# Spectral filter in blocks of 8 positions, with two frequencies in each 128-partition tile

## The edit

`HB` goes from 16 to 8 and `NQ` from 32 to 64. A tile of 128 partitions now holds two frequencies with 64 rows each. A filter matmul contracts 64 rows: one frequency's, in the lower or the upper half of the array's rows. For each `s` all three passes of the lower half are issued, then all three of the upper half, each half into a bank of its own. Each bank is copied and subtracted by itself, as before. There are 64 tiles in place of 128 (each read from memory with 324 or 306 elements a partition in place of 306 or 272), 256 banks as before (288 or 272 columns), and 768 filter matmuls as before. A step's mixing covers 17 or 18 matrices with 256 columns, 840 matmuls in all. One `q` now has 12 filter matmuls and 12 to 15 mixing matmuls; before it had 6 and 3, with 3 more at the end of most steps. Loads of the spectra `x` go in one transfer a group in place of 16, into a ring of 4. The end of the stage keeps its 16 transposes and 16 products.

```diff
 FT = 16
-HB = 16
-NQ = 32
+HB = 8
+NQ = 64
...
-    two = np.eye(2)
-    from_re, from_im = np.concatenate([re, -im], 1), np.concatenate([im, re_b], 1)
-    t["filter_dft"] = np.stack([np.kron(two, from_re), np.kron(two, from_im)], 1)
-    t["segment_dft"] = np.concatenate([np.kron(np.eye(2), part_[:NQ]) for part_ in (re, im_p)], 1)
+    t["filter_dft"] = np.stack([np.concatenate([re, -im], 1), np.concatenate([im, re_b], 1)], 1)
+    t["segment_dft"] = np.concatenate([re[:NQ], im_p[:NQ]], 1)
     wt = np.where(q == 0, 1.0, 2.0)[:, None] / (2 * NQ)
-    inv = np.zeros((NQ, 2, 2, 2, NQ))
-    for s in range(2):
-        inv[:, s, 0, s], inv[:, s, 1, s] = wt * re[:NQ].T, wt * im_p[:NQ].T
-    t["block_idft"] = inv.reshape(128, 2 * NQ)
+    t["block_idft"] = np.stack([wt * re[:NQ].T, wt * im_p[:NQ].T], 1).reshape(2 * NQ, NQ)
     i = np.arange(TAPS)
...
-def some_spectra(a, g, n):
-
-    row = HB // 2 * ROW
-    return sub(a["xt_d"], (n * NQ + g * QG) * row, [[ROW, HB // 2], [row, QG], [1, ROW]])
+def some_spectra(a, g, first, count):
+
+    return sub(a["xt_d"], (128 * QP * g + first) * ROW, [[ROW, count], [128 * ROW, QP], [1, ROW]])
 
...
             def load_first(j):
                 sp.wait_ge(x_stored[j % 2], 16 * (j // 2 + 1))
-                for n in range(4 * j, 4 * j + 4):
-                    sp.dma_start(stu.x_first[8 * n:8 * n + 8, :, :, :].rearrange("p q s d -> p q (s d)"), some_spectra(a, 0, n))                      .then_inc(stu.x_first_loaded, 16)
+                for half in range(2):
+                    at = 64 * half + 2 * HB * j
+                    sp.dma_start(stu.x_first[at:at + 2 * HB, 0:QP, :, :].rearrange("p q s d -> p q (s d)"),
...
-NC = 4
-KC = [9, 9, 9, 8]
-K0 = [0, 9, 0, 9]
-PAR = [0, 0, 1, 1]
+NC = 2
+KC = [FT + 2, FT + 1]
 DL = 2 * HB
 COFF = [2 * DL * sum(KC[:c]) for c in range(NC)]
 GW = 2 * DL * sum(KC)
-QG = 8
-NGROUPS = NQ // QG
+QP = 4
+NGROUPS = NQ // (2 * QP)
+XRING = 4
 ROW = 2 * HW
 
 
...
     STEPS = NGROUPS * NC
-    TILES = STEPS * QG
-    RING, BANKS = 8, 6
-    FIRST_PARTS = [slice(q, q + 2) for q in range(0, QG, 2)]
-    TW = 17 * 2 * max(KC)
+    TILES = STEPS * QP
+    PER_GROUP = NC * QP
+    RING, SLOTS = 8, 3
+    COLS = 64 * QP
+    TW = (HB + 1) * 2 * max(KC)
...
-        psw = k.ps("s9_psw", [128, BANKS, 512], ctx)
+        psw = k.ps("s9_psw", [128, SLOTS, 2, 512], ctx)
...
             def load_t(m):
-                n, q = m // QG, m % QG
-                c, width = n % NC, 17 * 2 * KC[n % NC]
+                n, q = m // QP, m % QP
+                c, width = n % NC, (HB + 1) * 2 * KC[n % NC]
                 if m >= RING:
-                    sp.wait_ge(filt_done, 2 * (m - RING) + 2)
+                    sp.wait_ge(filt_done, 4 * (m - RING) + 4)
                 sp.dma_start(raw[:, m % RING, 0:width],
-                             sub(a["g_d"], (n // NC * QG + q) * GW + COFF[c], [[NQ * GW, 8], [2 * KC[c], HB], [1, width]]))\
+                             sub(a["g_d"], (n // NC * QP + q) * 4 * SEGS * GW + COFF[c], [[GW, 4 * SEGS], [2 * KC[c], HB], [1, width]]))\
                   .then_inc(raw_loaded[m % RING], 16)
...
-        def spread(t, n, q, s):
-            g, c = n // NC, n % NC
-            at = 64 * q + 32 * (s if PAR[c] == 0 else 1 - s)
-            return t[:, n % 2, 0:KC[c], at:at + 32]
-
-        def bank(n, q, s):
-            i, kc = 2 * (n * QG + q) + s, KC[n % NC]
-            return psw[:, i % BANKS, 0:32 * kc].rearrange("p (j k) -> p k j", k=kc)
+        def spread(t, n, q, s, half):
+            c, to = n % NC, s if n % NC == 0 else 1 - s
+            columns = t[:, n % 2, 0:KC[c], 64 * q:64 * q + 64].rearrange("p k (h s j) -> p h k s j", h=2, s=2)
+            return columns[:, half, :, to, :]
+
+        def bank(n, q, s, half):
+            i, kc = 2 * (n * QP + q) + s, KC[n % NC]
+            return psw[:, i % SLOTS, half, 0:2 * HB * kc].rearrange("p (j k) -> p k j", k=kc)
 
         def keep(act, g):
             act.wait_ge(m_done, NC * (g + 1))
-            dst = y[:, :, 32 * g:32 * g + 32].rearrange("e r (f c) -> e f r c", c=2)
-            act.activation(dst, acc[:, g % 2, :].rearrange("e (f r c) -> e f r c", f=2 * QG, c=2), ACT.Copy).then_inc(acc_copied, 1)
+            for s in range(2):
+                src = acc[:, g % 2, 0:COLS].rearrange("e (f s r c) -> e f s r c", s=2, r=HB, c=2)[:, :, s, :, :]
+                dst = y[:, s, :, 4 * QP * g:4 * QP * g + 4 * QP].rearrange("e r (f c) -> e f r c", c=2)
+                act.activation(dst, src, ACT.Copy).then_inc(acc_copied, 1)
 
         @block.scalar
         def _(act):
...
                 if n >= 2:
                     act.wait_ge(m_done, n - 1)
-                for q in range(QG):
-                    m = n * QG + q + 2
+                for q in range(QP):
+                    m = n * QP + q + 2
                     if m < TILES:
-                        take(m // QG, m % QG)
+                        take(m // QP, m % QP)
                     for s in range(2):
-                        act.wait_ge(filt_done, 2 * (n * QG + q) + s + 1)
-                        act.activation(spread(w[0], n, q, s), bank(n, q, s), ACT.Copy).then_inc(w_high, 1)
+                        for half in range(2):
+                            act.wait_ge(filt_done, 4 * (n * QP + q) + 2 * s + half + 1)
+                            act.activation(spread(w[0], n, q, s, half), bank(n, q, s, half), ACT.Copy).then_inc(w_high, 1)
                     next_x_high(act, n, q)
-                if n % NC == 0 and n:
-                    keep(act, n // NC - 1)
+                    if n % NC == 1 and n > 1 and q == 0:
...
-                    m = n * QG + q + 2
+                for q in range(QP):
+                    m = n * QP + q + 2
                     if m < TILES:
-                        low(m // QG, m % QG)
+                        low(m // QP, m % QP)
                     for s in range(2):
-                        v.wait_ge(w_high, 2 * (n * QG + q) + s + 1)
-                        v.tensor_tensor(spread(w[1], n, q, s), bank(n, q, s), spread(w[0], n, q, s).bitcast(F32), ALU.subtract)\
-                         .then_inc(w_ready, 1)
+                        for half in range(2):
+                            v.wait_ge(w_high, 4 * (n * QP + q) + 2 * s + half + 1)
+                            v.tensor_tensor(spread(w[1], n, q, s, half), bank(n, q, s, half),
+                                            spread(w[0], n, q, s, half).bitcast(F32), ALU.subtract).then_inc(w_ready, 1)
                     next_x_low(v, n, q)
             for j in range(OWN):
                 v.wait_ge(returned, j // 4 + 1)
...
             def filt(n, q):
-                g, c, m = n // NC, n % NC, n * QG + q
+                g, c, m = n // NC, n % NC, n * QP + q
                 pe.wait_ge(t_ready, m + 1)
-                if g == 0 and c == 0 and q % 2 == 0:
-                    pe.wait_ge(first_ready, q // 2 + 1)
+                if g == 0 and c == 0:
+                    pe.wait_ge(first_ready, q + 1)
                 if g and c == 0 and q == 0:
-                    pe.wait_ge(xs_ready, QG * g)
+                    pe.wait_ge(xs_ready, QP * g)
                 for s in range(2):
                     i, kc = 2 * m + s, KC[c]
-                    first = 2 * kc if PAR[c] and s else 0
-                    if i >= BANKS:
-                        pe.wait_ge(w_ready, i - BANKS + 1)
-                    passes(pe.matmul, psw[:, i % BANKS, 0:32 * kc], [x[:, g % 2, q, s, :] for x in xs],
-                           [t[:, m % RING, first:first + 32 * kc] for t in tf]).then_inc(filt_done, 1)
+                    first = 2 * kc if c and s else 0
+                    for half in range(2):
+                        if i >= SLOTS:
+                            pe.wait_ge(w_ready, 2 * (i - SLOTS) + half + 1)
+                        rows = slice(64 * half, 64 * half + 64)
+                        mm = passes(pe.matmul, psw[:, i % SLOTS, half, 0:2 * HB * kc], [x[rows, g % XRING, q, s, :] for x in xs],
+                                    [t[rows, m % RING, first:first + 2 * HB * kc] for t in tf])
+                        mm.then_inc(filt_done, 1)
 
             def mix(n, kk):
                 g, c = n // NC, n % NC
                 if kk == 0:
-                    pe.wait_ge(w_ready, 2 * QG * (n + 1))
+                    pe.wait_ge(w_ready, 4 * QP * (n + 1))
                     if c == 0 and g >= 2:
-                        pe.wait_ge(acc_copied, g - 1)
-                mats = stu.mo if PAR[c] else stu.me
-                mm = passes(pe.matmul, acc[:, g % 2, :], [x[:, K0[c] + kk, :] for x in mats],
+                        pe.wait_ge(acc_copied, 2 * (g - 1))
+                mats = (stu.me, stu.mo)[c]
+                mm = passes(pe.matmul, acc[:, g % 2, 0:COLS], [x[:, kk, :] for x in mats],
                             [x[:, n % 2, kk, :] for x in w], c == 0 and kk == 0, c == NC - 1 and kk == KC[c] - 1)
                 if kk == KC[c] - 1:
```

(108 more changed lines are left out.)

59 lines of the change are left out of this document (31 added, 28 removed).

## The program it belongs to

```python
def _stu_conv(phi, u, n):
    ...
    Vf = jnp.fft.rfft(phi, n=n, axis=0)
    Uf_p = jnp.fft.rfft(u, n=n, axis=1)
    Uf_m = jnp.fft.rfft(u * sgn3, n=n, axis=1)
    U_plus = jnp.fft.irfft(Vf[None, :, :, None] * Uf_p[:, :, None, :], n=n, axis=1)[:, :sl]
    U_minus = jnp.fft.irfft(Vf[None, :, :, None] * Uf_m[:, :, None, :], n=n, axis=1)[:, :sl]
    U_minus = U_minus * sgn[None, :, None, None]
    return (U_plus, U_minus)

def _compute_spectral(u, sigma, phi, Mpp, Mpm):
    U_plus, U_minus = _stu_conv(phi, u, PADDED_SL)
    s = sigma ** SIGMA_POW
    out = jnp.einsum('btkd,k,kde->bte', U_plus, s, Mpp)
    return out + jnp.einsum('btkd,k,kde->bte', U_minus, s, Mpm)
```

## Baseline

| what | value |
|---|---|
| time of three runs | 739.77 us median, 737.49 to 772.96 |
| profiled execution's span, slowest core | 741.8 us |
| TensorE matmuls, busy of the span | 537.6 us (72%) |
| VectorE | 499.0 us (67%) |
| ScalarE | 368.0 us (50%) |
| filter stage, first to last filter matmul | 394.1 to 599.3 us |
| in 540 to 560 us: TensorE, VectorE, ScalarE busy | 20.00, 15.72, 14.99 of 20 us, clock 1.00 |
| in 500 to 520 us | 16.94, 12.30, 11.61 of 20 us, clock 0.91 |
| filter matmuls of the stage | 768, of 288 or 256 columns |
| mixing matmuls of the stage | 420, of 512 columns |
| splitting the 128 tiles `t` (L2410, L2374), busy | VectorE 58.9 us, ScalarE 57.7 us |

### Its profile

One profiled execution on the slowest core, in us unless ns is written; L12 is line 12 of the kernel. 1 busy time (PEld: TensorE's weight loads), 2 busy tenths in 40 slices (PEclk: granted clock), 3 DMA queues, 4 the chain that ended last, 5 costly groups with the idle time before them and its releaser, 6 DMA issues. The chain is left out here.

```text
span 741.8 us, 9432 instructions; the slowest of 8 cores (724.7 to 741.8 us)
## 1 busy us (share of the span) xinstructions
PE 537.6 (72%) x2943; PEld 401.9 (54%) x2943; DVE 499.0 (67%) x1326; ACT 368.0 (50%) x817; POOL 187.7 (25%) x311
## 2 busy tenths in 40 slices
PE   0774637992746968621726899998999992999785
PEld 0552312220526756411526798997999882777673
DVE  5979687995555878787508587885878826322168
ACT  0354115331755778507627586875877843221043
POOL 0385457964436123335100000000000000000006
PEclk9997587997787999955557999999999996999967
DMA  6696489247740000004764434334344251000000
GB/s 167 209 266 199 96 169 206 57 100 136 189 119 0 1 1 1 0 0 124 209 182 147 123 96 151 102 104 129 96 111 143 78 128 44 1 0 1 0 1 29
DMA packets 78548, 72.64 MB, mean 98 GB/s; under 512 B 12273, under 2 KB 73649, under 8 KB 76578
## 3 DMA queue, kind: packets, MB, share of 16 engines
q1 hardware_dynamic: 76690, 68.30, 34.3%
q10 hardware_dynamic: 1232, 1.64, 1.3%
q0 software_dynamic: 576, 2.10, 1.0%
HBM read 56.17 MB, written 14.40 MB: 95 GB/s over the span
## 5 line engine op out<-in xcount | busy, mean ns | idle before, releaser
L2426 DVE TENSOR_TENSOR s_w_low<-s_psw,s_w_high 128x288 fp32r<-128x288 f32 (+1 forms) x256 | 106.4, 447 | 22.5 <-ACT s_w_high L2390 22.4
L2390 ACT ACTIVATE s_w_high<-s_psw 128x288 fp32r<-128x288 f32 (+1 forms) x256 | 100.5, 407 | 31.5 <-PE s_psw L155 30.4
L153 PE MATMUL s_psw<-s_t_high,s_x_high 128*128 128x288 f32 (+1 forms) x256 | 76.8, 300 | 22.6 <-DVE s_t_low L2410 22.4
L154 PE MATMUL s_psw<-s_t_high,s_x_low 128*128 128x288 f32 (+1 forms) x256 | 75.9, 296 | 0.0
L155 PE MATMUL s_psw<-s_t_low,s_x_high 128*128 128x288 f32 (+1 forms) x256 | 75.8, 296 | 0.0
L2410 DVE TENSOR_TENSOR s_t_low<-s_t_low,s_t_high 128x306 fp32r<-128x306 f32 (+1 forms) x128 | 58.9, 461 | 22.0 <-ACT s_t_high L2374 21.8
L2374 ACT ACTIVATE s_t_high<-s_t_low 128x306 fp32r<-128x306 f32 (+1 forms) x128 | 57.7, 452 | 21.4 <-DMA s_t_low<-g_d 12.5
L2539 POOL MEMSET stu_me_low<- 128x24 f32 x4 | 0.3, 123 | 264.8 <-POOLq L2266 264.8
L153 PEld LDWEIGHTS s_psw<-s_t_high,s_x_high 128*128 128x128 f32 x256 | 49.4, 193 | 30.7 <-DVE s_t_low L2410 25.5
L154 PEld LDWEIGHTS s_psw<-s_t_high,s_x_low 128*128 128x128 f32 x256 | 49.4, 193 | 5.3
L155 PEld LDWEIGHTS s_psw<-s_t_low,s_x_high 128*128 128x128 f32 x256 | 49.4, 193 | 0.0
(11 more groups left out here) (467 smaller groups left out, 1506.5 us busy)
## 6 DMA issues: line engine op xcount, KB each, us to landing
s_t_low<-g_d SPq DMA_DIRECT2D x96, 153.0 KB
s_t_low<-g_d SPq DMA_DIRECT2D x32, 136.0 KB
xt_d<-xa SPq DMA_DIRECT2D x4, 1024.0 KB, 5.2
s_mload<-in_M_phi_plus SPq DMA_DIRECT2D x6, 512.0 KB, 8.8
s_mload<-in_M_phi_minus SPq DMA_DIRECT2D x6, 512.0 KB, 10.2
s_x_low<-xt_d SPq DMA_DIRECT2D x48, 64.0 KB
g_d<-big SPq DMA_DIRECT2D x2, 1120.0 KB, 7.7
acts<-in_x SPq DMA_DIRECT2D x4, 512.0 KB, 8.4
```

Of the source, the lines that this page charges most:

```text
L153: matmul(out, lhs[0], rhs[0], start=start, stop=False)
L154: matmul(out, lhs[1], rhs[0], start=False, stop=False)
L2390: act.activation(spread(w[0], n, q, s), bank(n, q, s), ACT.Copy).then_inc(w_high, 1)
L2426: v.tensor_tensor(spread(w[1], n, q, s), bank(n, q, s), spread(w[0], n, q, s).bitcast(F32), ALU.subtract)\
```

## Measured

The edit cost 7.3% of the run time.

The changed kernel took 791.98 us (median of 4, 791.12 to 795.46), the kernel before 739.03 us beside it (median of 4 too). The ratio is 1.0726, with a 95% interval of 1.0696 to 1.0755: 7.3% slower, where 721 us were forecast. One of the four runs of the kernel before was in a slower state of the chip (772.96 us), and the ratio leaves it out: the median of the other three is 738.29 us.

What follows compares the result with a forecast made beforehand. The prediction took TensorE to be the bound where the change acts. It summed -25 (paired halves) + 6 (changes between half and all rows) - 2 (sooner start) + 2 (new waits) = -19 us, to 721 us, range 702 to 744 us.

Steps and rivals of the forecast that it cites:

- what of the change lies on the path that sets the end: Filter stage, where the change acts: TensorE is the bound, busy in all of 20 us from 540 to 560 us.
- The two halves of the array work at once: Filter stage, TensorE: 3 of 12 filter matmuls of a q hide behind neighbours of the other half, 25 us saved.
- The cost of going between half and all rows: Filter stage, TensorE: the array changes 128 times between half and all rows, 0.05 us each, 6 us back.
- VectorE and ScalarE get free time off the path: Splitting tiles: halving them takes some 29 us each from VectorE and ScalarE, which are off the path.
- the stage starts 2 us sooner: Filter stage start: one piece of x and one tile to split first, so the first filter matmul starts about 2 us sooner.
- The new waits of 2 us for larger bursts of banks: Filter stage: larger bursts of banks may bring short new waits, 2 us added.
- The strongest way to the other side: Changes between half and all rows: each empties the array and shows a full weight load, 38 us, giving about 753 us.

## Afterwards

### Why the prediction was wrong

The change was forecast at 721 us, 2.5% faster; it took 791.98 us, 7.3% slower. **The main cause is the layout of two stores to memory, which the prediction left out of its sum.** The change puts the frequency outermost in the scratch arrays `xt_d` and `g_d`, and the stores, still one transfer for 128 partitions, got an outermost dimension of 2. Such a transfer kept 2 of 16 DMA engines busy (a mean share of 0.13 to 0.14, 51 to 57 GB/s, two packets under way at a time), and 1 MB took 19.8 us in place of 5.2 us. Four such stores of `xt_d`, one behind the other, stand in series with the reads that start the filter stage. Behind the narrowed stores of `g_d` in the same queue stands a small copy for which VectorE waits in the attention stage: it was issued at 99.0 us in place of 78.2. Written as transfers with 64 rows outermost, to the same addresses, `xt_d` alone gave back 57.4 us (734.56 us), and `xt_d` and `g_d` together 82.5 us (709.45 us, ratio to before 0.9601, 0.954 to 0.9661). A store of `xt_d` with outermost dimension 2, put into the kernel before with its rows still side by side, cost it 62 us (800.02 against 737.72 us). The Trainium skill says this of such a copy ("DMA: Bandwidth & Descriptors", section "Why a DMA increments its semaphore by 16 and not by 1"): the number of engines is the largest up to 16 that divides the slowest dimension of both sides, so 2 and 128 give 2. By that rule, the trace agrees: 2 of 16 is 0.125, and 0.12 to 0.14 were measured.

Step by step:

- **The step that failed: what of the change lies on the path that sets the end.** The prediction took the filter stage to be the whole of it and counted the gains there; of the transfers it said nothing. The diff had the new shape of both stores, and the trace before showed the path they lie on: ScalarE waited 13.4 us for the first spectra, which are read back from `xt_d`, with TensorE idle 17.6 us. A stage that waits for a transfer before the change must be priced with that transfer's new shape.
- **The two halves of the array work at once: right, and mis-sized.** Only 3 of the 12 filter matmuls of a `q` (one tile's turn) were expected to hide behind a neighbour, 25 us in all, since the lower half's three passes stand in the queue ahead of the upper's. In the trace after they run in pairs, 6 turns of 12 hidden, which is 64 x 6 x 0.13 = 50 us. Issuing the two halves' passes in turn changed nothing (710.09 against 709.45 us, both with the two stores written with 64 rows outermost): no more was to be had by the order.
- **The cost of going between half and all rows: right in kind, mis-sized.** 6 us were forecast, 0.05 us a change, on the ground that the attention stage shows hardly any gap. Measured are 0.2 us a change: in the timeline after, the last matmul before a change takes a turn of 0.21 to 0.23 us and the first behind it 0.22 to 0.24 us, where 0.11 to 0.13 us are usual. The kernel before, where both kinds of matmul use all rows, shows no such gap: its last filter matmul before a mixing one took its usual 0.13 us. The count of 128 was a little high too: the first of the 16 steps has no mixing and the last mixing has no filter matmuls, so there are 119 changes, 24 us.
- **VectorE and ScalarE get free time off the path, and the stage starts 2 us sooner:** their busy time fell by 27 and 36 us, without worth of its own. What it gave is fewer stalls: on the slowest core, TensorE's idle time inside the stage fell from 5.0 to 0.5 us before filter passes and from 3.2 to 0.1 us before mixing passes, and ScalarE's wait for the transfers of `t`, which are half as many, from 12.5 to 3.0 us. The new waits of 2 us for larger bursts of banks did not come: TensorE's passes waited 0.3 us for VectorE to free a bank. The sooner start did not show: with both stores written with 64 rows outermost the first filter matmul came 35.3 us behind the first `xt_d` store at the median of the eight cores, where it was 34.5 us before.
- **The strongest way to the other side, a weight load in full at each change, 753 us:** the cost per change came out at 0.2 us, nearer to this picture's 0.3 than to the 0.05 that the sum used, and the stage was still shorter. The kernel did get slower, but elsewhere.

The sum for the filter stage on the slowest core: 50 us less by paired turns, 24 us more at the borders between half and all rows, 7.6 us less of waits, so 33.6 us less; measured are 35.5 us less (205.2 to 169.7 us), and the other 2 us are not split further. By the medians of the eight cores it is 31 us less (200.6 to 169.8 us), for the other cores of the kernel before had shorter stages. So with the two stores written with 64 rows outermost the change does what it was made for, and by more than forecast: 709.45 us are 4.0% faster than the kernel before, where 2.5% were forecast. That the two are this near is in part luck, as the gain by pairs and the cost of a change were both too small in the sum and partly offset each other.

### What to carry to other kernels

When a change reorders a scratch array in memory, read each transfer's dimensions anew, the outermost first: a leading 2 left 2 of 16 DMA engines working and made 1 MB take 19.8 us in place of 5.2. The sign in a profile is a DMA share of 0.13 with a store in flight and all engines idle; the cure is to write the transfer once for each value of that dimension, at the same addresses. And price the whole diff, not only the stage that its title names: this change's filter stage was 31 to 35 us shorter as meant, and two stores ahead of it cost 82.5 us.

### What the runs showed of the hardware

- Two half-row streams of matmuls keep pace by themselves, whatever the order in the queue (709.45 and 710.09 us). Where one half had to wait, the halves ran out of step. The rows don't name the half, but within a half the passes come in the order L148, L149, L150, each 0.24 us behind the last at this clock of 0.50. At the start of the changed kernel's filter stage the trace records

```profile
480.63 0.44 PE L150 MATMUL s_psw<-s_t_low,s_x_high 64*128 64x288 f32 x1
480.76 0.44 PE L149 MATMUL s_psw<-s_t_high,s_x_low 64*128 64x288 f32 x1
480.87 0.51 PE L148 MATMUL s_psw<-s_t_high,s_x_high 64*128 64x288 f32 x1
481.00 0.44 PE L150 MATMUL s_psw<-s_t_low,s_x_high 64*128 64x288 f32 x1
```

  Read so, 480.63 and 480.87 us belong to the half that runs ahead, the lower one, and 480.76 and 481.00 us to the upper. The lower half begins the first pass of its next bank at 480.87 us, before the upper half begins the last pass of its bank at 481.00 us, though the latter stands ahead in the queue. The Trainium skill ("TensorE: Matmul & The Clock Gate", section "Part 3: Packing small matmuls — row/col tiling") has matmuls of different row groups overlap, which the trace confirms, but says that they start strictly in program order; the starts recorded here do not, and the measurement decides.
- Changing between 64-row and 128-row matmuls costs about 0.2 us at the clock of 1.00, shown as 0.1 us more on the last turn before and on the first turn after. The Trainium skill ("TensorEngine Tiling (Array Packing)", section "Key Properties") says that a change of tiling mode drains the engine; by that rule, the trace agrees. Not every such change shows it: in the attention stage of the kernel before, at the clock of 0.50 and with 512 columns, a matmul of all rows started 0.44 us behind a pair of 64-row ones, about the time of one there. Why it cost nothing there is open.
- A store with outermost dimension 2 slows what is issued behind it in the same queue: the 512 KB of `u_d` took 23.1 us in place of 5.4 us in the changed kernel, and 23.3 us in the kernel before with such a store put in.
